# The bias of fourteen output blocks, moved into the scaling of the LoRA products

**Profiler page.** How to read it: one execution, slowest core, us unless ns; L and a number is a source line. 1 busy time by engine, 2 the same in 40 slices (tenths; PEclk the granted TensorE clock), 3 DMA queues, 4 the chain that set the end, 5 groups by cost and what they waited for, 6 DMA issues and landing times.

```text
span 221.7 us, 4721 instructions; the slowest of 8 cores (219.1 to 221.7 us)
## 1 busy us (share of the span) xinstructions
PE 209.7 (95%) x1846; PEld 169.6 (77%) x1846; DVE 181.9 (82%) x383; ACT 152.0 (69%) x219; POOL 27.8 (13%) x39
## 2 busy tenths in 40 slices
PE   2697999999999999999999999999999999999993
PEld 1595899879989889998444444788888888888882
DVE  6389998999998799985998898499789889991154
ACT  2468889999999992832079798599459958921400
POOL 4000018850000000000004031101000300110200
PEclk9999999989989999999999899898998999999999
DMA  6999993659768003474539929985482441082162
GB/s 137 284 324 327 358 301 131 193 167 262 244 197 262 19 3 103 136 240 110 174 95 296 181 60 168 254 234 95 137 227 112 52 96 47 0 120 74 6 92 95
DMA packets 11493, 35.53 MB, mean 160 GB/s; under 512 B 1584, under 2 KB 2096, under 8 KB 9328
## 3 DMA queue, kind: packets, MB, share of 16 engines
q1 hardware_dynamic: 9216, 30.47, 44.7%
q0 software_dynamic: 2256, 4.76, 13.9%
HBM read 27.36 MB, written 7.86 MB: 159 GB/s over the span
## 4 chain that ended last, share of the span: by engine, by line
PE 82%; DVE 8%; issue 3%; DMA 3%; ACT 2%; SPq 1%; DVEq 0%; ACTq 0%
PE Y L1382 13%; PE Y L1363 12%; PE Y L1367 12%; PE C L1285 7%; PE Y L1444 6%; PE Y L1446 6%; PE Y L1445 6%; PE C L1444 3%; PE C L1446 3%; PE C L1445 3%; DMA T<-tconv 3%; PE C L1301 2%; DVE W L855 2%; PE C L1393 2%; PE Z L1446 2%
## 5 line engine op out<-in xcount | busy, mean ns | idle before, releaser
L1363 PE MATMUL Y<-h,W 128*128 128x256 f16 (+1 forms) x208 | 56.7, 302 | 0.3 <-DVE W L855 0.3
L1367 PE MATMUL Y<-h,W 128*128 128x256 f16 (+1 forms) x208 | 56.7, 302 | 0.0
L1382 PE MATMUL Y<-h,W 128*128 128x256 f16 (+1 forms) x208 | 31.6, 307 | 0.0
L496 POOL DMA_DIRECT2D out<-T x14 | 12.1, 867 | 150.8 <-ACT T L598 141.7
L522 ACT ACTIVATE junk<-raw 128x2048 bf16<-128x2048 f32 x16 | 30.5, 1909 | 0.7 <-DMA raw<-wt 0.5
L1285 PE MATMUL C<-T,xh 128*128 128x256 f16 (+1 forms) x336 | 29.5, 247 | 0.8 <-DVE xh L819 0.3
L1285 PEld LDWEIGHTS C<-T,xh 128*128 128x128 f16 x336 | 26.4, 98 | 3.4 <-DVE xh L819 0.8
L1382 PEld LDWEIGHTS Y<-h,W 128*128 128x128 f16 x208 | 20.5, 100 | 8.5 <-issue 3.5
L1446 PE MATMUL Y<-xf,W 128*128 128x256 f16 x96 | 26.6, 277 | 0.0
L1444 PE MATMUL Y<-xf,W 128*128 128x256 f16 x96 | 26.6, 277 | 0.0
L1445 PE MATMUL Y<-xf,W 128*128 128x256 f16 x96 | 26.6, 277 | 0.0
(11 more groups left out here) (191 smaller groups left out, 458.1 us busy)
## 6 DMA issues: line engine op xcount, KB each, us to landing
raw<-wt SPq DMA_DIRECT2D x16, 1024.0 KB, 7.1
xres<-xr SPq DMA_DIRECT2D x16, 256.0 KB, 5.3
out<-xres SPq DMA_DIRECT2D x15, 256.0 KB, 3.2
xf<-xc SPq DMA_DIRECT2D x7, 516.0 KB, 10.8
out<-T POOLq DMA_DIRECT2D x14, 256.0 KB, 6.3
T<-tconv SPq DMA_DIRECT2D x2, 384.0 KB, 7.3
xf<-xc SPq DMA_DIRECT2D x2, 258.0 KB, 6.2
out<-xres SPq DMA_DIRECT2D x2, 128.0 KB, 1.8
```

The lines of the kernel that those rows point to most:

```text
L1363: nc.tensor.matmul(o, w0, hh, start=kb == 0, stop=False)
L1367: nc.tensor.matmul(o, w1, hh, start=False, stop=False)
L1382: my = nc.tensor.matmul(o, w16(2 * b + kb // HKB, 0)[:, kb % HKB * P:(kb % HKB + 1) * P], hl, start=False, stop=kb == KB - 1)
```

**Old kernel.**

| what | value |
|---|---|
| time, median of 3 runs | 223.01 us (222.89 to 223.46) |
| the profiled execution: its time, its span on the slowest core (6) | 223.51 us, 221.7 us |
| TensorE matmul busy | 209.7 us (95%) |
| VectorE busy | 181.9 us (82%) |
| ScalarE busy | 152.0 us (69%) |
| GpSimd busy | 27.8 us (13%) |
| mean granted TensorE clock, cores 0 to 7 | 0.974, 0.973, 0.974, 0.974, 0.977, 0.977, 0.966, 0.966 |

**Reference program.**

```python
h = conv1d(x, weight, groups=4, pad=4) + (c @ c_weight.T)[:, :, None] + bias   # x: 32 x 128 x 2048
y = einsum('bth,oh->bto', h, W_base) + b_base            # W_base: 2048 x 2048, b_base: 2048
z = einsum('bth,erh->bter', h, lora_A[active])           # 4 active experts, rank 8
contribs = einsum('bter,eor->bteo', z, lora_B[active]) * 2
alpha = softmax(log(prior + 1e-12) + logits)             # logits from h and router_W
out = x + y + einsum('bteo,bte->bto', contribs, alpha)
```

**Change tried.** For blocks 0 to 13 the bias is no longer added to the residual; it is the bias operand of ScalarE's scaling of the block's LoRA product, whose function becomes Identity in place of Copy. VectorE then waits for the load of the residual itself. Blocks 14 and 15 keep their instruction, at its place. The wait for the load of the biases moves to the first scaling.

```diff
             def leave_lora(b):
+                if b == 0:
+                    act.wait_ge(in_bb, 16)
                 act.wait_ge(z_ready, 2)
                 act.wait_ge(l_done, b + 1)
                 if b >= LT:
                     act.wait_ge(lora_in[b % LT], 16 * (b // LT))
                 for t in range(NT):
                     ins = nc.scalar.activation(lt[:, b % LT * COL + t * P:b % LT * COL + (t + 1) * P], C[:, b % 3, t * P:(t + 1) * P],
-                                               ACT.Copy, scale=linv[:, t:t + 1])
+                                               ACT.Identity, bias=biasT[:, b:b + 1], scale=linv[:, t:t + 1])
                 ins.then_inc(l_free, 1)
 
             def add_bias(b):
-                if b == 0:
-                    act.wait_ge(in_bb, 16)
                 act.wait_ge(xr_in[b % NX], 16 * (b // NX + 1))
                 nc.scalar.activation(xres[:, b % NX, :], xres[:, b % NX, :], ACT.Identity, bias=biasT[:, b:b + 1]).then_inc(biased, 1)
...
             sum_w(3)
-            add_bias(0)
-            add_bias(1)
             high_x(8)
...
-            add_bias(2)
...
-            add_bias(3)
             sum_w(6)
-            add_bias(4)
             sum_w(7)
...
-            add_bias(5)
             high_w(6, 0)
-            add_bias(6)
...
-            add_bias(7)
...
-            add_bias(8)
-            add_bias(9)
...
-                if n < NPAIR:
-                    for b in pair_of(n):
+                if n == NPAIR - 1:
+                    for b in ADDED:
                         add_bias(b)
...
+            def residual_in(b):
+
+                if b in ADDED:
+                    dve.wait_ge(biased, b - ADDED[0] + 1)
+                else:
+                    dve.wait_ge(xr_in[b % NX], 16 * (b // NX + 1))
+
             def undo_pair(b):
...
-                dve.wait_ge(biased, b + 1)
+                residual_in(b)
...
             def leave(u):
...
-                dve.wait_ge(biased, b + 1)
+                residual_in(b)
                 dve.wait_ge(y_done, u + 1)
...
             def add_lora(b):
                 dve.wait_ge(z_ready, 2)
-                dve.wait_ge(biased, b + 1)
+                residual_in(b)
                 dve.wait_ge(l_done, b + 1)
```

**Effect.** Run time stayed within half a per cent, down by 0.23%.

The changed kernel takes 222.93 us (median of 42 runs) beside 223.36 us of the kernel before (42 runs). The ratio is 0.9977, with a 95% interval of 0.9966 to 0.9987: faster by 0.23%, about half a microsecond.

What follows compares the result with a forecast made beforehand. TensorE was taken to set the time from 40 to 215 us. The sum was 9.9 us off ScalarE but only 0 to 0.3 us off the path, giving 222.9 us, range 222.1 to 223.7.

Steps and rivals of the forecast that it cites:

- waits for nothing that the change touches: TensorE, 40 to 215 us: one wait, 0.3 us for VectorE's low half of W, never for ScalarE.
- within 0.3%: Time of the whole kernel: a change of at most 0.3% either way, given a chance of 0.67.
- what could move the time either way: TensorE's granted clock: ScalarE's earlier work may shift its low stretches; cores 5 and 6 differ by 0.011 and 2.6 us.
- The step that failed: ScalarE's 56 scalings of LoRA products: each to keep its 0.39 us with the added operand, its size being unchanged.
- 9.9 us off ScalarE: Fourteen bias additions removed from ScalarE, 0.71 us each by their median; some 3.4 us of it before 66 us.
- the freed time: ScalarE before the copies of the quarter products: its 17.7 us wait for TensorE was to grow longer.
- the strongest way to a slower kernel: Slowest core gets 0.005 less granted clock, costing 1.2 us, for 224.2 us; slower by over 0.3% had chance 0.14.
- The forecast of no loss on the path: TensorE's path: 0 to 0.3 us off, its one wait not shortened save by chance, the end unchanged.

**Why the prediction was right, and where it was not.**

The prediction said 222.9 us with "within 0.3%" as the likeliest, because TensorE sets the time from 40 to 215 us and waits for nothing that the change touches. So it forecast that fourteen instructions less on ScalarE take next to nothing off the time. The median was 222.93 us beside 223.36 us, a ratio of 0.9977 (0.9966 to 0.9987).

- **The main cause of the outcome: nothing came off TensorE's path.** From the first matmul of block 0 to the last matmul, less what the stretches at a lower clock cost (0.17 of their length by TensorE's own steps), the kernel took 173.04 us before and 173.00 us after (mean of 8 cores). That ScalarE's load wasn't what held it was shown by leaving the bias of those blocks out altogether at a full clock: ScalarE busy 143.7 us in place of 152.0, this part of the time 173.02 us, and the time 0.9999 of the kernel before (0.9985 to 1.0013).
- **The 0.23% that is left** stands in the traces in the granted clock: on the mean core the stretches at 0.81 cost 5.3 us before and 3.6 us after, and TensorE got to block 0 0.28 us earlier. Those are one execution each, and the changed kernel alone varies as much: 223.27 us in its executions with a mean clock under 0.976, 222.57 us in those with 0.980 or more. That the change brings the better clock is not shown: every later comparison came at a mean clock of 0.998 or more, where no stretch at 0.81 was recorded in a profile. The forecast was for 0.1 us off a kernel of 223.01 us; measured were 0.43 us off one of 223.36 us. That the median fell within 0.03 us of the forecast is luck in part. The prediction had named the clock as what could move the time either way, and priced it by two cores (2.6 us of span for 0.011 of clock). That rate was rough: between those two cores 1.6 us came from a longer way through the matmuls (179.16 and 177.55 us) and 0.97 us from a later start.
- **The step that failed: the scalings of the LoRA products were expected to keep their 0.39 us.** A scaling of a LoRA product took 389 ns before and 474 ns after. With the function changed to Identity but no bias operand named it took 389 ns, so the 0.09 us are the price of the operand that is read per partition. The Trainium skill, ScalarE: Activation LUTs, section What ACT_TABLE_LOAD costs, says that each such operand adds about 93 ns; the trace agrees, 85 ns from 389 to 474. Fifty-six of them made 5.1 us, and the forecast "9.9 us off ScalarE" became 3.4 us (152.0 to 148.6).
- **Two smaller terms were off too.** The 9.9 us were fourteen times the duration of one addition of the bias; as ScalarE's instructions overlap (0.71 us for one, 1.32 us for two in a row), leaving them out without lengthening anything took 8.3 us. And the freed time was to lengthen ScalarE's wait for TensorE before the copies of the quarter products: it was 17.7 us before and 17.8 us after.
- **What followed from that step was missed as well.** The prediction took the strongest way to a slower kernel to be the clock. The one that the runs showed was in the scalings. At a clock of 0.999 the changed kernel was slower in all three comparisons: 218.77 us beside 217.94 (1.0037), 219.33 beside 218.30 (1.0051), 218.89 beside 218.30 (1.0022). TensorE stood still for 0.8 us ahead of the last product of the first pair, since the 24 longer scalings of blocks 0 to 5 put off ScalarE's cast of that product's operand (T4) by 2.2 us and with it the addition on VectorE that this product waits for by 1.5 us, where 0.8 us of slack was left. With the operand kept for blocks 6 to 13 only, the wait was gone (173.02 us from block 0's first matmul to the last one, instead of 173.84). With sixteen more matmuls ahead of the pair it was gone too (174.8 us, as in the kernel before with the same matmuls, on seven of eight cores).
- **Why that did not show in the measured case:** there the stretches at 0.81 brought TensorE to that product later. The addition was done 2.15 to 2.33 us ahead of it on the four cores with a mean clock of 0.973 to 0.977, and 0.49 to 0.65 us ahead on the four with 0.984 to 0.987. The forecast of no loss on the path was right for this clock by luck: it had neither the longer scalings nor this slack in its sum.
- **That the fourteen instructions were off the path held.** At the full clock the kernel before with the longer scalings, all sixteen additions of a bias kept, lost as much as the changed kernel (1.0037 both). With the operand left out and the fourteen instructions gone, nothing was won (0.9999).

**What to carry to other kernels.**

An operand that is folded into an existing instruction isn't free: count the instruction's number and its price (here 56 times 0.09 us against 14 times 0.71 us), and look where in the program they stand, not only at the sum. Work was taken from places where ScalarE had time, and half as much put back, part of it into a chain (ScalarE's cast, VectorE's low parts and addition, TensorE) that had 0.8 us of slack. And a slack read where TensorE's clock is lower is larger: it was 1.7 to 2.4 us in the kernel before at a clock of 0.97, and 0.8 us at 1.00 with scalings as short, since TensorE is faster there and a scaling takes as long (389 and 387 ns).

**What was unexpected in the hardware.**

The granted clock went in stretches at 0.81 of full speed, which lies between the two levels of 1.2 and 2.4 GHz, and pairs of cores shared them. On core 0 (windows as above; before, then after) there were two of 15 us before, and one after:

```profile
122.50:137.50 15.00, 15.00 (x59) 6.23 (x58) 13.18 (x16) 14.06 (x22) 2.56 (x3) 0.81 0.70 151
147.60:162.60 15.00, 15.00 (x116) 12.43 (x115) 12.72 (x23) 9.30 (x12) 0.85 (x1) 0.81 0.48 113
```

```profile
122.50:137.50 15.00, 15.00 (x77) 7.32 (x76) 12.10 (x16) 14.33 (x22) 2.55 (x3) 1.00 0.71 139
145.60:160.60 15.00, 15.00 (x118) 12.32 (x116) 13.39 (x27) 8.94 (x12) 0.85 (x1) 0.81 0.67 173
```

The two stretches before took 5.2 us (178.25 us from block 0's first matmul to the last one on this core, beside 173.02 us where the profile has no stretch), so one costs 2.6 us, over five times the effect that was measured. TensorE was busy all through them, and as busy in the same window at 1.00, so its busy time doesn't tell them apart. The Trainium skill, TensorE: Matmul & The Clock Gate, Part 1, section Seeing it yourself, tells of a peak-current limit that takes a whole die to 13/16 of the clock once three of its cores run dense matmuls. The level agrees, 0.8125. That it is the whole die doesn't: cores 4 and 5, counted from their own start, had their first stretch at 64.4 us and cores 6 and 7 theirs at 45 us in the same execution of the kernel before. And with all eight cores at the same matmuls, the profiled executions of the experiments have no stretch at 0.81; the kernel before was 2.3% faster there (217.94 us against 223.01). What brought the stretches in the one comparison and not in the others stays open. A comparison in which the two kernels don't share their chip can't tell a change of half a per cent from this.
